# A ring of 22 slots, ten early channels and a later wait between projection and triangle of a pair-update kernel

## The chip, the cores and the metric

The kernel runs on the 8 cores of one Trainium2 chip. All cores run the same program on data of their own; nothing is exchanged between them. The metric is the device time of the slowest core, in microseconds; lower is better.

## The reference

The input is a 384 x 384 x 128 tensor z. Two layers follow each other; the second works row by row on the result of the first. What matters here is the first:

```python
z_n = _layernorm(z, norm_g, norm_b)
a = _linear(z_n, Wa, ba) * jax.nn.sigmoid(_linear(z_n, Wga, bga))
b = _linear(z_n, Wb, bb) * jax.nn.sigmoid(_linear(z_n, Wgb, bgb))
x = jnp.einsum('bijd,bjkd->bikd', a, b)
x = _layernorm(x, normo_g, normo_b)
return z + _linear(x, Wo, bo) * jax.nn.sigmoid(_linear(z_n, Wgo, bgo))
```

For each of 128 channels d, `x` is the product of two 384 x 384 matrices. A core owns 48 of the 384 rows of `a`, `x` and the output, but needs all of `b`.

## The kernel before

Three stages follow each other, each in a block of its own; between two blocks all engines meet at a barrier.

**project** computes `b` for all 147,456 tokens and `a` for the core's own rows. The tokens come in 288 groups of 512. Two groups make one load of z, into `incoming`, a ring of 12 slots of 512 KB. ScalarE and GpSimd normalise a group (counted in `normed_act` and `normed_pool`), TensorE turns and multiplies it, ScalarE takes the sigmoid, and VectorE or GpSimd multiply by the gate into `gated_b`, two buffers of one batch (four groups) each. SP stores each of the 72 batches to `b_scratch` in HBM, channel by channel. The last batch (`store_last`) goes out group by group in four stores, counted in `last_stored`. GpSimd and VectorE write a buffer of `gated_b` only when the store before has landed (`gated_slot`). The last z load is issued with batch 65, so from then on slots of `incoming` come free.

**triangle** forms `x`. A channel of `b` is 128 x 1152 numbers (576 KB): partition p holds tokens 1152 p to 1152 p + 1151. A ring of channels, `b_raw`, lies in `incoming`: 12 slots of z hold `B_RING` = 10 channels. The first 112 partitions (`EARLY_P`) of a channel are complete in HBM once 63 batches are stored. So SP loads these 112 partitions (504 KB) of the first `B_EARLY` = 6 channels already during the projection's last batches, in `load_b_early`, into slots that z no longer needs. In the triangle SP first loads the other 16 partitions (72 KB each, called rests here, line 839), then whole channels (line 836), each as soon as its slot has been multiplied. TensorE takes two channels (a pair) at a time: 12 matmuls (line 910), and three transposes of the pair before (line 921). ScalarE copies and squares, VectorE and GpSimd sum.

**finish** does the layer norm's rest, the second layer and the output. It loads its own data (`fgate`, `fz`) after the triangle.

At the end of its block in the projection SP waits for its stores:

```python
            wait_stored(batches - 1)
            sp.wait_ge(last_stored, 16 * BATCH_G)
```

The order of all DMAs but the program's table loads is the order in which SP's code issues them.

Of the kernel before, what the change touches and what calls it, by code (L numbers as in the profile page):

```python
# [23 lines left out]
GT = 4  # L24
# [31 lines left out]
B_EARLY = 6  # L56
B_RING = LOAD_RING * LOAD_G * GT * D // (LB * L)
# [55 lines left out]
def bass_pair_layers(nc, z_all, z_rows, weights, columns, rows, out):  # L113
# [7 lines left out]
    with ExitStack() as ctx:  # L121
# [34 lines left out]
        with ExitStack() as shorter:  # L156
            incoming = shorter.enter_context(nc.sbuf_tensor("incoming", [P, LOAD_RING * LOAD_G * GT * D], F32))
            b_loaded = [shorter.enter_context(nc.semaphore(f"b_loaded{k}")) for k in range(B_RING)]
            project(nc, z_all, b_dram, gate0_dram, {"weights": weights, "columns": columns, "rows": rows},
                    raw, const, rows_by_token, incoming, b_loaded)  # L160
            triangle(nc, rows_by_token, incoming, b_loaded, b_dram, x_sum, square_sum, const["identity"])
# [10 lines left out]
def project(nc, z_all, b_dram, gate0_dram, given, raw, const, at, incoming, b_loaded):  # L172
# [8 lines left out]

    early_loads = (loads - LOAD_RING) // 2
# [6 lines left out]
    with ExitStack() as ctx:  # L189
# [56 lines left out]
        last_stored = sem("last_stored")  # L246
# [100 lines left out]
        def _(sp):  # L347
# [27 lines left out]
            def load_b_early(d):  # L375
                last_load = loads - LOAD_RING + ((d + 1) * LB * L - 1) // (LOAD_G * GT * D)
                wait_normed(sp, LOAD_G * (last_load + 1))
                sp.dma_start(b_slot(incoming, d)[0:EARLY_P], b_channels(b_dram)[d, 0:EARLY_P])\
# [11 lines left out]
            for n in range(batches):  # L390
# [402 lines left out]
def b_slot(incoming, d):  # L793

    k = d % B_RING
# [3 lines left out]
def triangle(nc, a_then_x, incoming, b_loaded, b_dram, x_sum, square_sum, identity):  # L799
# [4 lines left out]
    with ExitStack() as ctx:  # L804
# [9 lines left out]
        b_raw = [b_slot(incoming, k) for k in range(B_RING)]  # L814
# [13 lines left out]
        sums_cleared = sem("sums_cleared")  # L828
        block = ctx.enter_context(nc.Block())

        @block.sync
        def _(sp):
# [40 lines left out]

# [581 lines left out]
```

## Time and profile before

| | |
|---|---|
| Time, median of 3 runs | 1068.99 us (1068.69 to 1069.05) |
| Span of the profiled execution, slowest core (2) | 1088.2 us |
| Spans of the eight cores in it | 1067.1 to 1088.2 us |
| TensorE busy in the span | 991.5 us, 91% |
| ScalarE | 787.3 us, 72% |
| VectorE | 758.4 us, 70% |
| GpSimd | 725.8 us, 67% |
| DMA, queue of the kernel's own transfers | 265.65 MB, 80.3% of 16 engines |

The profile is of one execution, taken on every core; its page describes the slowest, core 2. The time of a run is the slowest core's, with a little around the span. A span is cut into stretches below; the projection ends near 648 us on core 2, the triangle near 885 us. Engines are named PE (TensorE), ACT (ScalarE), DVE (VectorE), POOL (GpSimd) and SP. A q behind an engine's name is its sequencer, which issues DMAs and waits.

### The profile page before, as it was taken

The page shows a single profiled execution, that of the slowest core. Times are in us where ns is not written, and L with a number is a line of the kernel's source. Part 1 is how long each engine was busy: PE and PEld are TensorE (multiplying, and loading weights), DVE is VectorE, ACT ScalarE, POOL GpSimd, SP SyncE. Part 2 cuts the span into 40 slices and gives each one's busy share as a digit, 9 for nine tenths or more (in the row PEclk, how much of TensorE's full clock was granted, in tenths as well). Part 3 has the DMA queues.
Part 4 walks back from the last instruction along what each step waited for, and adds up shares of the span by engine and source line. Part 5 has one row for each costly group of instructions (what it writes and reads, how often), then busy time and mean ns, then how long its engine had stood idle before and what let it go on. Part 6 is the DMA issues. An engine that isn't in the chain of part 4 may idle for free. (4 is left out here: it accounts for less than half of the span.)

```text
span 1088.2 us, 19553 instructions; the slowest of 8 cores (1067.1 to 1088.2 us)
## 1 busy us (share of the span) xinstructions
PE 991.5 (91%) x5506; PEld 789.0 (73%) x5506; DVE 758.4 (70%) x2082; ACT 787.3 (72%) x1699; POOL 725.8 (67%) x773
## 2 busy tenths in 40 slices
PE   7999999999999999999999977778777769999993
PEld 6999998888888888888888864444444438888882
DVE  7766666999999999999999832222222246788887
ACT  3677777999999999999999972222222225788886
POOL 4766663898899888998889961322222235688885
PEclk9788888999999999999999998999999989999997
DMA  9667676999999999999999869999999955155422
GB/s 254 186 183 171 182 177 177 254 290 293 281 284 280 319 267 288 285 287 301 281 281 291 256 224 279 338 320 339 326 336 330 328 175 188 60 170 157 156 100 116
DMA packets 75226, 266.89 MB, mean 245 GB/s; under 512 B 7025, under 2 KB 25970, under 8 KB 66034
## 3 DMA queue, kind: packets, MB, share of 16 engines
q1 hardware_dynamic: 75122, 265.65, 80.3%
q8 instruction: 47, 0.77, 0.3%
q14 instruction: 57, 0.47, 0.2%
HBM read 171.25 MB, written 94.37 MB: 244 GB/s over the span
## 5 line engine op out<-in xcount | busy, mean ns | idle before, releaser
L676 POOL TENSOR_TENSOR gated_b<-linear,gate 128x512 f32<-128x512 f32 x192 | 248.1, 1292 | 109.6 <-ACT linear L619 78.2
L472 DVE TENSOR_TENSOR zt_low<-ps_zt,zt_high 128x512 fp32r<-128x512 f32 x288 | 198.0, 688 | 55.1 <-ACT zt_high L607 55.1
L439 DVE BATCH_NORM_STATS2 stats<-incoming 128x6 f32<-128x256 f32 x576 | 224.8, 426 | 5.5 <-DMA incoming<-z_all 5.5
L659 POOL TENSOR_TENSOR zn<-incoming,rstd 128x384 f32<-128x384 f32 x252 | 205.1, 829 | 0.0
L910 PE MATMUL ps_x<-incoming,a_then_x 128*48 128x384 f32 x768 | 145.5, 513 | 61.3 <-DMA incoming<-b_scratch 61.0
L613 ACT ACTIVATE gate<-ps_gate,bgb_col 128x512 f32<-128x512 f32 x267 | 185.3, 694 | 8.9 <-PE ps_gate L734 5.1
L607 ACT ACTIVATE zt_high<-ps_zt 128x512 fp32r<-128x512 f32 x288 | 174.4, 606 | 4.8 <-PE ps_zt L726 0.4
L886 POOL TENSOR_TENSOR square_sum<-square_sum,x_square 128x384 f32<-128x384 f32 x64 | 64.6, 1009 | 167.7 <-ACT x_square L872 167.6
L726 PE MATMUL ps_zt<-identity,zn 128*128 128x128 f32 x1152 | 175.7, 276 | 0.4 <-POOL zn L670 0.4
L726 PEld LDWEIGHTS ps_zt<-identity,zn 128*128 128x128 f32 x1152 | 146.6, 143 | 37.0 <-POOL zn L670 0.6
L867 ACT ACTIVATE x_out<-ps_x 128x384 f32<-128x384 f32 x64 | 31.4, 491 | 175.6 <-PE ps_x L910 175.6
L910 PEld LDWEIGHTS ps_x<-incoming,a_then_x 128*48 128x48 f32 x768 | 76.7, 182 | 104.0 <-issue 40.0
L849 DVE COPY a_then_x<-ps_turned 128x288 f32<-128x288 f32 x64 | 29.3, 458 | 171.1 <-ACT x_square L872 171.1
L619 ACT ACTIVATE linear<-ps_lin,bb_col 128x512 f32<-128x512 f32 x182 | 125.9, 692 | 7.0 <-PE ps_lin L734 4.5
L732 PE MATMUL ps_gate<-zt_high,b_low 128*128 128x512 f32 x252 | 120.0, 476 | 0.5 <-DVE a_then_x L485 0.5
L599 ACT ACTIVATE zn<-incoming,rstd 128x128 f32<-128x128 f32 x252 | 103.4, 410 | 0.0
L733 PE MATMUL ps_lin<-zt_low,b_high 128*128 128x512 f32 x252 | 100.4, 398 | 0.0
L734 PE MATMUL ps_gate<-zt_high,b_high 128*128 128x512 f32 x252 | 100.4, 398 | 0.0
L734 PE MATMUL ps_lin<-zt_high,b_high 128*128 128x512 f32 x252 | 100.0, 397 | 0.0
L732 PE MATMUL ps_lin<-zt_high,b_low 128*128 128x512 f32 x252 | 98.8, 392 | 0.0
L733 PE MATMUL ps_gate<-zt_low,b_high 128*128 128x512 f32 x252 | 97.6, 387 | 0.0
L1367 POOL TENSOR_TENSOR y_part<-proj,fgate 128x384 f32<-128x384 f32 x48 | 48.0, 1000 | 38.1 <-DVE proj L1243 38.1
(169 smaller groups left out, 2020.5 us busy)
## 6 DMA issues: line engine op xcount, KB each, us to landing
incoming<-z_all SPq DMA_DIRECT2D x144, 512.0 KB, 10.7
b_scratch<-gated_b SPq DMA_DIRECT2D x71, 1024.0 KB, 7.8
incoming<-b_scratch SPq DMA_DIRECT2D x122, 576.0 KB, 14.4
gate_scratch<-own_gates SPq DMA_DIRECT2D x36, 256.0 KB, 3.9
fgate<-gate_scratch SPq DMA_DIRECT2D x12, 768.0 KB, 7.4
fz<-z_rows SPq DMA_DIRECT2D x12, 768.0 KB, 9.0
out<-result SPq DMA_DIRECT2D x11, 768.0 KB, 3.8
incoming<-b_scratch SPq DMA_DIRECT2D x6, 504.0 KB, 9.1
```

Of the source, the lines that this page charges most:

```text
L439: dve.bn_stats(stats[s % STATS_RING][:, ((g % STATS_G) * GT + t) // 2, :], z_tiles(g)[:, t:t + 2].rearrange("p t c -> p c t")).then_inc(me ...
L472: dve.tensor_tensor(zt_low[g % zt_ring][:], ps_zt[g % turned_ring][:], zt_high[g % zt_ring][:].bitcast(F32), ALU.subtract).then_inc(low_do ...
L607: act.activation(zt_high[g % zt_ring][:], ps_zt[g % turned_ring][:], ACT.Identity).then_inc(high_done, 1)
L613: act.activation(gate[g % gate_slots][:], gate_bank(g)[:], ACT.Sigmoid, bias=const["bgb"][:, 0:1]).then_inc(sigmoid_done, 1)
L619: act.activation(linear[n % linear_slots][:], lin_bank(g)[:], ACT.Identity, bias=const["bb"][:, 0:1]).then_inc(linear_copied, 1)
L659: pool.tensor_tensor(zn[g % zn_ring][:, NORM_ACT:GT], z_tiles(g)[:, NORM_ACT:GT], scale, ALU.mult)\
L676: pool.tensor_tensor(to, linear[of_pool(g) % linear_slots][:], gate[g % gate_slots][:], ALU.mult)\
L726: last = pe.transpose(bank[:, t * P:(t + 1) * P], zn[g % zn_ring][:, t], const["identity"][:])
L732: pe.matmul(bank[:], w_low, zt_high[g % zt_ring][:], start=True, stop=False)
L733: pe.matmul(bank[:], w_high, zt_low[g % zt_ring][:], start=False, stop=False)
L734: return pe.matmul(bank[:], w_high, zt_high[g % zt_ring][:], start=False, stop=True)
L910: last = pe.matmul(ps_x[m % x_ring][e * HALF_P:e * HALF_P + R, 0:L], a_then_x[:, n, :, d], b_raw[d % B_RING][:, n * L:(n + 1) * L], start= ...
```

## The change

The ring of the triangle grows from 10 to 22 slots: ten in `incoming` as before, twelve in `b_more`, a buffer of the triangle's own, which lies in memory that the projection's buffers had. Ten channels instead of six are loaded in their first 112 partitions in the projection, at places written out in `EARLY_AT` (batches before the end, channel). Four more (10 to 13) are loaded in the same part at the triangle's start, before the last stores have landed. The wait for `last_stored` moves from the projection's end into the triangle, to SP and to ScalarE. The rests are loaded in three DMAs instead of one for each channel: ScalarE issues those of channels 0 and 1, and of 2 to 9; SP that of 10 to 13.

```diff
-B_EARLY = 6
-B_RING = LOAD_RING * LOAD_G * GT * D // (LB * L)
+B_EARLY = LOAD_RING * LOAD_G * GT * D // (LB * L)
+B_MORE = 12
+B_RING = B_EARLY + B_MORE
+
+MORE_EARLY = 4
+EARLY_AT = ((-5, 0), (-5, 1), (-5, 2), (-4, 3), (-4, 4), (-3, 5), (-3, 6), (-2, 7), (-2, 8), (-2, 9))
...
-                if n == early_loads:
+                if n == batches + EARLY_AT[0][0] - 1:
                     wait_stored(early_batches)
+                for before_end, d in EARLY_AT:
+                    if n == batches + before_end:
+                        load_b_early(d)
                 if n < batches - 1:
                     store(n)
                 else:
                     store_last()
-
-                for d in range(2 * (n - early_loads), 2 * (n - early_loads + 1)):
-                    if 0 <= d < B_EARLY:
-                        load_b_early(d)
             wait_stored(batches - 1)
-            sp.wait_ge(last_stored, 16 * BATCH_G)
...
+        more = sb("b_more", [P, B_MORE * LB * L])
+        b_raw = [first_b_slot(incoming, k) for k in range(B_EARLY)] + [first_b_slot(more, k) for k in range(B_MORE)]
...
+        def rest(part):
+            return (slice(0, PAIR), slice(PAIR, B_EARLY), slice(B_EARLY, B_EARLY + MORE_EARLY))[part]
+
+        def channels_of(slots, channels):
+            return slots[EARLY_P:, channels.start * LB * L:channels.stop * LB * L]\
+                .rearrange("p (d c) -> p d c", c=LB * L)
+
+        def rows_of(channels):
+            return b_view[channels, EARLY_P:].rearrange("d p c -> p d c")
...
-            for d in range(B_EARLY):
-                sp.dma_start(b_raw[d][EARLY_P:], b_view[d, EARLY_P:]).then_inc(b_loaded[d], 16)
-            for d in range(B_EARLY, D):
+            for d in range(B_EARLY, B_EARLY + MORE_EARLY):
+                sp.dma_start(b_raw[d][0:EARLY_P], b_view[d, 0:EARLY_P]).then_inc(b_loaded[d], 16)
+            sp.wait_ge(last_stored, 16 * BATCH_G)
+            sp.dma_start(channels_of(more, slice(0, MORE_EARLY)), rows_of(rest(2))).then_inc(rest_loaded[2], 16)
+            for d in range(B_EARLY + MORE_EARLY, D):
                 load_b(d)
...
+            act.wait_ge(last_stored, 16 * BATCH_G)
+            for part in range(2):
+                act.dma_start(channels_of(incoming, rest(part)), rows_of(rest(part))).then_inc(rest_loaded[part], 16)
             act.wait_ge(banks_cleared, x_ring)
...
-                loads = d // B_RING + (2 if d % B_RING < B_EARLY else 1)
-                pe.wait_ge(b_loaded[d % B_RING], loads * 16)
+                pe.wait_ge(b_loaded[d % B_RING], (d // B_RING + 1) * 16)
+                for part in range(3):
+                    if rest(part).start <= d < rest(part).stop:
+                        pe.wait_ge(rest_loaded[part], 16)
```

How SP's DMAs stand around the seam before, from the last z loads to the finish's first load (`b_scratch` is `b` in HBM; 128x2048 is the store of a batch, 112x1152 an early load, 16x1152 a rest, the two branches are the end of one block and the start of the next):

```order
L351 DMA incoming<-z_all 128x1024 x2
L355 DMA b_scratch<-gated_b 128x2048 x2
L378 DMA incoming<-b_scratch 112x1152 x2
L355 DMA b_scratch<-gated_b 128x2048
L378 DMA incoming<-b_scratch 112x1152 x2
L355 DMA b_scratch<-gated_b 128x2048
L378 DMA incoming<-b_scratch 112x1152 x2
L355 DMA b_scratch<-gated_b 128x2048 x2
L362 DMA b_scratch<-gated_b 128x512 x4
L189 UNCONDITIONAL_BRANCH
L831 UNCONDITIONAL_BRANCH
L839 DMA incoming<-b_scratch 16x1152 x6
```

And after, the same place of SP's program (`b_more` is the ring's second part; 16x4x1152 is the rest of four channels in one DMA):

```order
L380 DMA incoming<-b_scratch 112x1152 x3
L357 DMA b_scratch<-gated_b 128x2048
L380 DMA incoming<-b_scratch 112x1152 x2
L357 DMA b_scratch<-gated_b 128x2048
L380 DMA incoming<-b_scratch 112x1152 x2
L357 DMA b_scratch<-gated_b 128x2048
L380 DMA incoming<-b_scratch 112x1152 x3
L357 DMA b_scratch<-gated_b 128x2048
L364 DMA b_scratch<-gated_b 128x512 x4
L192 UNCONDITIONAL_BRANCH
L842 UNCONDITIONAL_BRANCH
L850 DMA b_more<-b_scratch 112x1152 x4
```

Three early loads instead of none stand between the last two whole stores, and ahead of each of the three stores before stands one more than before. The triangle begins with four early parts in place of six rests. Right behind them on SP stand the one rest load and eight whole loads that need no slot to come free.

ScalarE's program at the triangle's start, after the change; before it, the row behind the second branch was the first copy of `x_out`:

```order
L613 ACTIVATE gate<-ps_gate,bgb_col 128x512
L192 UNCONDITIONAL_BRANCH
L875 UNCONDITIONAL_BRANCH
L889 DMA incoming<-b_scratch 16x2x1152
L889 DMA incoming<-b_scratch 16x8x1152
L880 ACTIVATE x_out<-ps_x 128x384 x2
```

Two DMAs stand ahead of ScalarE's first copy, where none stood.

## Rows read from the trace of the kernel before

**Rows 1.** Spans and mean granted clock of the cores.

```profile
core 2: 1088.2 us, clock 0.951
...
core 7: 1067.1 us, clock 0.983
```

**Rows 2.** Busy time by stretch: core 2, then core 7.

```profile
core 2: us, PE busy (x) PEld busy (x) DVE busy (x) ACT busy (x) POOL busy (x), PEclk, DMA share, GB/s
40.00:200.00 160.00, 159.22 (x794) 146.37 (x793) 107.57 (x314) 120.68 (x250) 99.50 (x121) 0.83 0.71 181
...
40.00:200.00 160.00, 158.88 (x884) 143.50 (x883) 121.20 (x352) 136.21 (x283) 114.55 (x136) 1.00 0.74 211
```

**Rows 3.** The same columns, core 2, the projection's last batches.

```profile
612.00:638.00 26.00, 26.00 (x146) 21.63 (x144) 16.60 (x36) 25.71 (x53) 23.50 (x25) 1.00 0.94 270
```

**Rows 4.** The same, the triangle: core 2 twice, then core 7.

```profile
660.00:680.00 20.00, 17.26 (x92) 8.96 (x90) 4.61 (x10) 5.76 (x13) 5.06 (x5) 0.91 0.98 308
680.00:860.00 180.00, 136.58 (x759) 75.95 (x757) 47.06 (x102) 48.36 (x101) 51.49 (x51) 0.99 1.00 331
...
660.00:840.00 180.00, 135.92 (x762) 76.53 (x758) 46.74 (x102) 48.48 (x100) 51.18 (x51) 1.00 1.00 332
```

**Rows 5.** Waits, 640 to 886 us: who for whom, us in total, times, longest.

```profile
ACT x_out L867 <- PE ps_x L910: 175.6, 64, 13.5
...
PE ps_x L910 <- DMA incoming<-b_scratch: 61.0, 54, 9.8
```

**Rows 6.** TensorE by time, the last two pairs: start, us, instructions.

```profile
877.27 2.21 PE L910 MATMUL ps_x<-incoming,a_then_x 128*48 128x384 f32 x12
...
880.08 2.21 PE L910 MATMUL ps_x<-incoming,a_then_x 128*48 128x384 f32 x12
```

**Rows 7.** SP's issues in order of time, around the seam, and the next stage's first.

```profile
641.92 0.34 SPq L355 DMA_DIRECT2D b_scratch<-gated_b  x1
643.88 4.10 SPq L362 DMA_DIRECT2D b_scratch<-gated_b  x4
652.42 2.63 SPq L839 DMA_DIRECT2D incoming<-b_scratch  x6
...
885.81 0.32 SPq L1055 DMA_DIRECT2D fgate<-gate_scratch  x1
```

**Rows 8.** Busy time by stretch around the seam, core 2, columns as in rows 2.

```profile
638.00:643.00 5.00, 5.00 (x28) 4.16 (x27) 2.29 (x4) 4.49 (x9) 2.73 (x3) 1.00 0.21 87
643.00:650.00 7.00, 3.03 (x13) 2.09 (x12) 1.61 (x3) 3.01 (x5) 2.57 (x2) 0.89 0.72 278
650.00:653.00 3.00, 0.00 (x0) 0.00 (x0) 0.40 (x2) 0.00 (x0) 0.59 (x2) 0.50 0.03 10
653.00:657.00 4.00, 1.16 (x4) 0.57 (x6) 1.87 (x5) 0.00 (x0) 0.18 (x1) 0.50 0.72 133
```

**Rows 9.** SP's waits for DMAs at the seam: core 2 and its times, then core 7.

```profile
SPq L410 <- DMA b_scratch<-gated_b: 3.9, 1, 3.9
...
L410 SPq EVENT_SEMAPHORE  x2: 28/1944/3861, 648.0 to 651.9; - x2
...
SPq L410 <- DMA b_scratch<-gated_b: 3.5, 1, 3.5
```

**Rows 10.** The whole loads: count, KB each, median us to landing.

```profile
incoming<-b_scratch SPq DMA_DIRECT2D x122, 576.0 KB, 14.4
```

**Rows 11.** The rests (L839): ns to issue, first and last issue, landing.

```profile
L839 SPq DMA_DIRECT2D incoming<-b_scratch x6: 318/416/420, 652.4 to 654.6; - x6
...
DMA to landing us min/median/max: 2.6/3.2/3.4
```

**Rows 12.** The last normalising instructions of GpSimd and ScalarE, in order of time.

```profile
636.54 1.61 POOL L659 TENSOR_TENSOR zn<-incoming,rstd 128x384 f32<-128x384 f32 x2
...
638.36 0.39 ACT L599 ACTIVATE zn<-incoming,rstd 128x128 f32<-128x128 f32 x1
```

**Rows 13.** GpSimd's longest wait in the list of waits, 560 to 640 us.

```profile
POOL gated_b L676 <- DMA b_scratch<-gated_b: 5.9, 5, 1.4
```

More of the change, by code:

```diff
@@ L158, in bass_pair_layers @@
             b_loaded = [shorter.enter_context(nc.semaphore(f"b_loaded{k}")) for k in range(B_RING)]
+            last_stored = shorter.enter_context(nc.semaphore("last_stored"))
             project(nc, z_all, b_dram, gate0_dram, {"weights": weights, "columns": columns, "rows": rows},
-                    raw, const, rows_by_token, incoming, b_loaded)
-            triangle(nc, rows_by_token, incoming, b_loaded, b_dram, x_sum, square_sum, const["identity"])
+                    raw, const, rows_by_token, incoming, b_loaded, last_stored)
+            triangle(nc, rows_by_token, incoming, b_loaded, last_stored, b_dram, x_sum, square_sum, const["identity"])
         finish(nc, z_rows, gate0_dram, rows_by_token, x_sum, square_sum, out, const)
@@ L169, with project @@
 ROWS_SIZE = sum(copies for _, copies in ROWS) * D
-def project(nc, z_all, b_dram, gate0_dram, given, raw, const, at, incoming, b_loaded):
+def project(nc, z_all, b_dram, gate0_dram, given, raw, const, at, incoming, b_loaded, last_stored):
     batch = BATCH_G * GROUP
@@ L180, in project @@
     loads = groups // LOAD_G
-    early_loads = (loads - LOAD_RING) // 2
     early_batches = EARLY_P * LB * L // batch
@@ L377, in load_b_early @@
                 wait_normed(sp, LOAD_G * (last_load + 1))
-                sp.dma_start(b_slot(incoming, d)[0:EARLY_P], b_channels(b_dram)[d, 0:EARLY_P])\
+                sp.dma_start(first_b_slot(incoming, d)[0:EARLY_P], b_channels(b_dram)[d, 0:EARLY_P])\
                     .then_inc(b_loaded[d], 16)
@@ L790, in b_channels, with first_b_slot, triangle @@
     return b_dram.rearrange("d (p c) -> d p c", p=P)
-def b_slot(incoming, d):
-    k = d % B_RING
+def first_b_slot(incoming, k):
     return incoming[:, k * LB * L:(k + 1) * LB * L]
-def triangle(nc, a_then_x, incoming, b_loaded, b_dram, x_sum, square_sum, identity):
+def triangle(nc, a_then_x, incoming, b_loaded, last_stored, b_dram, x_sum, square_sum, identity):
     b_view = b_channels(b_dram)
@@ L812, in sem @@
             return ctx.enter_context(nc.semaphore(name))
-        b_raw = [b_slot(incoming, k) for k in range(B_RING)]
         x_out = [sb(f"x_out{k}", [P, L]) for k in range(out_ring)]
         x_square = [sb(f"x_square{k}", [P, L]) for k in range(2)]
+        more = sb("b_more", [P, B_MORE * LB * L])
+        b_raw = [first_b_slot(incoming, k) for k in range(B_EARLY)] + [first_b_slot(more, k) for k in range(B_MORE)]
         ps_x = [ps(f"ps_x{k}") for k in range(x_ring)]
@@ L828, in triangle @@
         sums_cleared = sem("sums_cleared")
+        rest_loaded = [sem(f"rest_loaded{k}") for k in range(3)]
         block = ctx.enter_context(nc.Block())
+        def rest(part):
[5 more added lines that the diff above has]
+            return b_view[channels, EARLY_P:].rearrange("d p c -> p d c")
         @block.sync
```

1 line of the change is left out of this document (removed).

## The prediction

> **What bounds the kernel now.** I read the cores' spans first, then the busy time by stretch, then the engines' waits and the order of time around the seam between projection and triangle. The profiled execution spans 1088.2 us on core 2, 19.2 us over the median of the runs, 1068.99. Core 7's span, 1067.1, lies near the median [rows 1]. The stretch 40 to 200 us shows why: core 2 was granted 0.83 of TensorE's clock there, core 7 all of it [rows 2]. That is the projection, far from the change. From 600 us on the two cores look alike but for an offset of some 18 us, so I take durations from core 2, check the largest on core 7, and put the difference on the median.
>
> The part of the program that the change touches has two bounds. In the projection's tail ScalarE is busy 25.71 of 26 us [rows 3]. In the triangle it is the DMA: from 680 to 860 us the engines' share is 1.00 at 331 GB/s, and core 7 gives 1.00 and 332 [rows 4]. TensorE is busy 136.58 of 180 us [rows 4], and its one wait is for loads: 61.0 us in 54 places [rows 5]. Where its data are there, a pair of channels takes it 2.81 us (877.27 to 880.08) [rows 6]. 64 such pairs are 180 us; the loads take a good 220. So the triangle ends when the last load lands plus a fixed 6 us (880.08, the last pair, to 885.81, the next stage's first issue) [rows 6, 7]. The question for each edit is only when the stream of loads ends.
>
> Where is that stream not running? Between 638 and 643 us the DMA share is 0.21, between 643 and 650 it is 0.72, between 650 and 653 it is 0.03, and from 653 to 657 it moves only 133 GB/s [rows 8]. The hole at 650 has an owner: SP waits 3.9 us for the last stores (3.5 us on core 7) [rows 9], from 648.0 on, and issues its next load at 652.42 [rows 7].
>
> **The change part by part.** The bytes are the same in all, so I count what the triangle's stream must carry and when it may start.
>
> (a) *The wait moves.* SP no longer waits for the last stores at the projection's end. It still waits there for the stores before them. The last of these was issued at 641.92 [rows 7], and the list of SP's waits has no entry for it: its one wait for a DMA is that for the last stores [rows 9]. So it is no new stall, unless loads put ahead of it delay it (d). SP's first load of the triangle moves from 652.4 to about 648.5: **-3.9 us**. Behind the moved wait on SP stand the rest load of channels 10 to 13 and then every whole load; ahead of it are four loads of 504 KB, which are 6.2 us of stream, longer than the 3.9 us waited. ScalarE takes over the other wait and two issues; behind them is its first copy of x, which stood idle 13.5 us for TensorE anyhow [rows 5]. Nothing of that reaches the end.
>
> (b) *Fewer bytes behind the seam.* Before, the triangle issues 122 whole channels of 576 KB [rows 10] and six rests of 72 KB, and the tail six loads of 504 KB. Now it issues 114 whole ones, four of 504 KB (3.5 channels) and 14 rests. That is 4.5 channels less without the rests. A channel is 589,824 bytes, at 331 GB/s 1.78 us [rows 4]: **-8.0 us**.
>
> (c) *Eight more rests.* A rest touches only 16 partitions. Its bytes at the stream's rate would take 0.22 us. But the six of before were issued from 652.4 to 654.6 and landed 2.6 to 3.4 us after issue, so from 655.0 to 658.0: 3.0 us for five intervals, 0.60 us each [rows 11]. In that stretch the DMA share is 0.72 at 133 GB/s, less than half the rate per busy share of the stream [rows 8]. So eight more cost between 1.8 and 4.8 us. Ten of the 14 now come from ScalarE's queue and run beside the large loads of SP's queue, which can fill some of it; four stand in SP's own line. I take 0.40 each, **+3.2 us**.
>
> The Trainium skill ("SBUF — State Buffer", Door 1: The DMA port swizzle) says that a transfer's rate depends on how many of 16 ports its partitions reach, at 27.2 GB/s each; the last 16 partitions reach four, so 109 GB/s or 0.68 us a rest (an estimate from that page). The trace's 0.60 us is near it and stands in the sum. By the page's figure with nothing hidden (c) would be +5.4 us, by the plain bytes +1.8 us. It is the rule that speaks most against this change; the first rival below is that case, worked out from rows.
>
> (d) *Four more loads in the projection's tail.* They don't vanish. At the stream's rate they are 4 x 1.56 = 6.2 us, at the tail's mixed rate of 270 GB/s 4 x 1.91 = 7.6 us [rows 3, 4]. Idle DMA time in the tail is 3.95 us from 638 to 643 (share 0.21) and 1.96 us from 643 to 650 (0.72) [rows 8], 5.9 in all. What does not fit pushes the last stores, and so the stream, back: 0.3 to 1.7 us, and up to 3.7 if the second hole can't be used. I take **+1.0 us**. Do they find the hole? The last three wait for the last groups to be normalised, which is GpSimd's and ScalarE's work: the last such instruction ends at 638.15 on GpSimd and at 638.75 on ScalarE [rows 12]. So they are issued some 3 us before the store at 641.92 and don't hold it on SP's queue. Ahead of each of the three stores before that one stands one early load more than now.
>
> That can make these stores land up to 1.9 us later. GpSimd already waits for such stores, 5.9 us in five places from 560 to 640, the longest 1.4 [rows 13]. The list has no wait of ScalarE's in that stretch, so the slack of the gate's slots covers it. I cost it at nothing; without cover it is some 1.9 us.
>
> (e) *The ring of 22 slots.* SP's wait for a free slot goes further ahead, so more loads are outstanding. With ten slots the DMA share was already 1.00, so a deeper queue has nothing to fill: 0.
>
> (f) *TensorE's start.* Pairs 0 to 4 wait for the rests, the next two for the third rest load. It starts a few us earlier or later than now; with 2.81 us a pair against 3.56 us for its loads it has over 40 us in hand over the triangle. 0.
>
> Sum: -3.9 - 8.0 + 3.2 + 1.0 = **-7.7 us**, so 1068.99 - 7.7 = **1061.3 us**. Bounds: with the rests at 1.8 and the tail at 0 it is -10.1 (1058.9); with 4.8 and 3.7 it is -3.4 (1065.6).
>
> **The rivals.**
> *Rests at their full price, none hidden.* Their packets sit at the head of each engine's line and hold the large loads too. (c) becomes +4.8 and (d) its 1.7: -5.4, 1063.6. For it: 133 GB/s at a share of 0.72. Against it: two queues now share the engines. It lies inside the forecast's bounds; I give it 20% as a case of its own.
> *No change.* The tail has no room: the four loads at 1.91 us each go wholly on top, the rests at 4.8, and the seam's gain is used up: -3.9 - 8.0 + 4.8 + 7.6 = +0.5, 1069.5. Against it stand the 3.95 us at share 0.21. 7%.
> *Slower.* More loads outstanding slow the stream itself. While the queue filled, 660 to 680 us, it ran at 308 GB/s [rows 4], 1.91 us a channel; if the 114 whole loads ran so, the kernel loses 114 x 0.13 = 14.8 us and ends near 1076. It decides from 1.85 us a channel on (7.7 / 114 = 0.07 more). Against it: loads landed 14.4 us after issue in the median [rows 10], eight deep already, and the rate held at 331. 5%.
> *More than forecast.* After the rests, whole loads also came slowly at first (the 308 GB/s stretch); with the stream started under cover of the four early parts that may shrink: up to 3 us more, 1057. 9%.
>
> **How the numbers follow.** The forecast has 59%, the rests' rival 20%, more than forecast 9%, no change 7%, slower 5%. The range from 1058.0 to 1065.8 takes in both bounds of the sum and leaves out the two last cases and most of "more": some 8 in 10. A measurement of this kernel can tell about 0.2%, 2.1 us, from no change. Faster by more than that: 0.88; within it: 0.07; slower: 0.05.
>
> **What would show it.** (a) SP's wait at the projection's end gone and its first triangle load within 1 us of its last store's issue. (b) 114 whole loads at 331 GB/s. (c) the rests landing 5 to 8 us after their wait, with a dip in GB/s while they run. (d) a share near 0.9 where 638 to 643 us showed 0.21, and the last stores landing at most 2 us later after their issue. (e, f) TensorE without DMA waits for the first 15 to 25 pairs, then the old rhythm, and a last pair that starts 7 to 8 us earlier measured from the projection's end. I would be wrong if ScalarE showed waits in the tail, if the stream's rate fell under 325 GB/s, or if the rests took over 1 us each.

## The result: half the gain that was forecast

The kernel after takes 1065.69 us, the median of 5 runs (1063.62 to 1065.92); before, 5 runs on the same chip gave 1068.99 (1067.65 to 1069.50). The ratio is 0.9965, with a 95% interval of 0.9953 to 0.9977: 3.7 us less, 2.5 to 5.0. The forecast was 7.7 less. The sign is right; about half of the size is missing.

The spans after, and the cores' clock:

```profile
core 1: 1058.0 us, clock 0.975
...
core 5: 1063.8 us, clock 0.970
```

All eight cores lie between 1058.0 and 1063.8 us; before, the shortest span, core 7's, was 1067.1, and the slowest core's clock was lower [rows 1]. So I compare durations at the seam, not positions.

SP's waits after, on core 5, from 590 to 700 us:

```profile
SPq L192 <- DMA b_scratch<-gated_b: 4.5, 1, 4.5
```

This answers to the 3.9 us at L410 [rows 9]. The wait for the four last stores is gone, and at the end of the same block SP now waits 4.5 us for the store before them. SP's program there, by time (start, us, instruction):

```profile
618.68 3.78 SPq L380 DMA_DIRECT2D incoming<-b_scratch  x3
624.79 0.34 SPq L357 DMA_DIRECT2D b_scratch<-gated_b  x1
626.77 3.91 SPq L364 DMA_DIRECT2D b_scratch<-gated_b  x4
635.73 1.78 SPq L850 DMA_DIRECT2D b_more<-b_scratch  x4
637.57 0.80 SPq L852 DMA_DIRECT2D b_more<-b_scratch  x1
638.41 6.32 SPq L847 DMA_DIRECT2D b_more<-b_scratch  x8
```

and ScalarE's:

```profile
637.57 1.02 ACTq L889 DMA_DIRECT2D incoming<-b_scratch  x2
651.26 0.49 ACT L880 ACTIVATE x_out<-ps_x 128x384 f32<-128x384 f32 x1 [22.34 <-PE ps_x L928]
```

The first row of SP's program is the last three early loads (the third of them goes out at 622.15). The whole store that was issued at 624.79 landed at 635.30, 10.5 us later. The ten early loads of this core took 9.4 to 12.2 us each to land, and the last three landed at 628.4, 631.3 and 632.7, all after the store was issued. SP's first load of the triangle goes out at 635.73, 5.1 us after the issue of the last small store ended its row at 630.68; before, that distance on core 2 was 4.4 us [rows 7]. So on this core the moved wait brought nothing.

Busy time by stretch, core 5, the columns of rows 2:

```profile
605.00:634.00 29.00, 23.89 (x126) 19.36 (x125) 11.72 (x17) 23.23 (x45) 19.75 (x19) 0.96 0.99 307
634.00:637.00 3.00, 0.00 (x0) 0.00 (x0) 1.06 (x3) 0.00 (x0) 0.77 (x2) 0.50 0.38 145
637.00:643.00 6.00, 0.00 (x0) 0.00 (x0) 1.21 (x4) 0.00 (x0) 0.00 (x0) 0.50 0.91 236
643.00:652.00 9.00, 4.11 (x12) 1.30 (x12) 0.00 (x0) 0.49 (x1) 0.00 (x0) 0.50 1.04 178
652.00:655.00 3.00, 0.01 (x2) 0.04 (x2) 0.00 (x0) 0.00 (x0) 0.00 (x0) 0.50 0.99 141
655.00:661.00 6.00, 6.00 (x25) 2.56 (x27) 0.73 (x2) 0.98 (x2) 0.69 (x1) 0.65 1.02 401
661.00:680.00 19.00, 19.00 (x111) 9.91 (x107) 6.64 (x15) 6.61 (x14) 7.47 (x8) 1.00 1.00 331
680.00:850.00 170.00, 137.40 (x774) 76.49 (x774) 47.60 (x104) 50.11 (x104) 52.10 (x52) 1.00 1.00 335
```

The tail is full now (0.99 at 307 GB/s, against the share of 0.21 in its hole before [rows 8]). Behind it stands a smaller hole of 3 us, and then 12 us in which the engines are wholly busy and move only 178 and 141 GB/s. That stretch ends when the last rest lands: 655.59. The large loads pay with the rests: the fourth 504 KB part, issued at 637.03 ahead of every rest, landed only 16.9 us later, where the first took 5.1. Then 401 GB/s follow for 6 us, in which a part of the loss comes back. The stream then runs at 331 to 335 GB/s, as before [rows 4].

The loads by kind (count, KB each, median us from issue to landing):

```profile
b_scratch<-gated_b SPq DMA_DIRECT2D x71, 1024.0 KB, 7.5
b_more<-b_scratch SPq DMA_DIRECT2D x64, 576.0 KB, 20.7
incoming<-b_scratch SPq DMA_DIRECT2D x50, 576.0 KB, 20.7
...
b_more<-b_scratch SPq DMA_DIRECT2D x4, 504.0 KB, 9.0
b_scratch<-gated_b SPq DMA_DIRECT2D x4, 256.0 KB, 6.5
...
incoming<-b_scratch ACTq DMA_DIRECT2D x1, 576.0 KB, 16.9
b_more<-b_scratch SPq DMA_DIRECT2D x1, 288.0 KB, 18.0
incoming<-b_scratch ACTq DMA_DIRECT2D x1, 144.0 KB, 9.3
```

There are 114 whole loads, as forecast, and with more of them outstanding each takes 20.7 us instead of 14.4 [rows 10]. The rests land 9.3 to 18.0 us after issue; alone at the head of the line they took 2.6 to 3.4 [rows 11].

Waits of core 5, 630 to 890 us:

```profile
ACT x_out L880 <- PE ps_x L928: 168.8, 64, 22.3
...
PE ps_x L928 <- DMA incoming<-b_scratch: 37.8, 20, 18.2
...
PE ps_x L928 <- DMA b_more<-b_scratch: 17.3, 21, 1.4
```

TensorE starts later, waits 18.2 us once and makes up for it; its waits for loads in the two buffers are 55.1 us, against 61.0 [rows 5]. Its last pairs still follow the loads:

```profile
852.85 2.21 PE L928 MATMUL ps_x<-b_more,a_then_x 128*48 128x384 f32 x12 [0.85 <-DMA b_more<-b_scratch]
...
855.66 2.21 PE L928 MATMUL ps_x<-b_more,a_then_x 128*48 128x384 f32 x12
```

GpSimd's waits for stores in the tail are no more in total than they were, though the longest is longer (560 to 640 us; before 5.9, 5, 1.4 [rows 13]):

```profile
POOL gated_b L676 <- DMA b_scratch<-gated_b: 3.7, 3, 2.1
```

In most of the runs that follow one die (four cores) or both ran at a lower granted clock and took longer, so whole times are not compared there: beside the seam's clock of the next section stands the mean span of the dies that were not disturbed, with its standard error, against the kernel before on the same chip.

### The profile page after: what moved, and what is told of

It reads as the page before. It is cut to its first block and busy times, and to the rows that moved or that the text cites. A ratio compares the mean times of both kernels' runs of the same rounds, so it can differ in the third digit from the quotient of the medians.

```text
span 1063.8 us, 19561 instructions; the slowest of 8 cores (1058.0 to 1063.8 us)
## 1 busy us (share of the span) xinstructions
PE 973.6 (92%) x5506; PEld 770.5 (72%) x5506; DVE 756.8 (71%) x2082; ACT 787.5 (74%) x1699; POOL 726.6 (68%) x773
## 5 line engine op out<-in xcount | busy, mean ns | idle before, releaser
L726 PE MATMUL ps_zt<-identity,zn 128*128 128x128 f32 x1152 | 172.2, 272 | 0.5 <-POOL zn L670 0.5
L726 PEld LDWEIGHTS ps_zt<-identity,zn 128*128 128x128 f32 x1152 | 144.1, 141 | 36.9 <-POOL zn L670 0.7
L928 PE MATMUL ps_x<-incoming,a_then_x 128*48 128x384 f32 x360 | 70.1, 524 | 38.2 <-DMA incoming<-b_scratch 37.8
L928 PE MATMUL ps_x<-b_more,a_then_x 128*48 128x384 f32 x408 | 75.1, 501 | 17.4 <-DMA b_more<-b_scratch 17.3
L928 PEld LDWEIGHTS ps_x<-incoming,a_then_x 128*48 128x48 f32 x360 | 35.3, 184 | 60.6 <-issue 36.0
## 6 DMA issues: line engine op xcount, KB each, us to landing
b_more<-b_scratch SPq DMA_DIRECT2D x64, 576.0 KB, 20.7
incoming<-b_scratch SPq DMA_DIRECT2D x50, 576.0 KB, 20.7
```

The lines of the kernel that those rows point to most:

```text
L726: last = pe.transpose(bank[:, t * P:(t + 1) * P], zn[g % zn_ring][:, t], const["identity"][:])
L928: last = pe.matmul(ps_x[m % x_ring][e * HALF_P:e * HALF_P + R, 0:L], a_then_x[:, n, :, d], b_raw[d % B_RING][:, n * L:(n + 1) * L], start= ...
```

## A clock for the seam

One core is one case: SP's first load came 0.96 us after the last store's issue on one core and 5.58 us on another. So from each profile I take six times on each of its eight cores, with the issue of the last small store as zero, and average over the cores:

- S: the time the last whole store takes from issue to landing (a duration)
- F: SP's first load of the triangle is issued
- M: TensorE's first matmul of the triangle starts
- C14: 113 loads are still to land; channels 0 to 14 are in, in all kernels but the two that put whole loads between rests
- C28: 99 loads are still to land
- L: the last load has landed

From C28 on all kernels do the same at 1.76 to 1.80 us a load, so an edit's worth at the seam is its C28. L adds 99 loads whose rate varies by 0.02 to 0.03 us between profiles of one kernel, so it carries 2 to 3 us of noise. C28 scatters over the cores of one profile with a standard deviation of 0.7 to 2.2 us, and its means differ by up to 0.9 us between the four profiles of before; the stretch from F to C14 is steadier, 23.1 to 23.5 us in those four.

| kernel | S | F | M | C14 | C28 | L |
|---|---|---|---|---|---|---|
| before, 4 profiles: mean | 4.1 | 3.8 | 7.2 | 27.1 | 52.0 | 229.1 |
| before, 4 profiles: range | 4.0-4.2 | 3.7-4.2 | 7.0-7.6 | 26.9-27.7 | 51.6-52.5 | 228.0-230.6 |
| after (timed run's profile) | 8.2 | 3.3 | 14.8 | 25.4 | 49.3 | 223.8 |
| after, another chip | 8.3 | 3.4 | 15.0 | 25.0 | 49.8 | 227.0 |

C28 comes 2.2 to 2.7 us earlier, not 8.7 (the forecast's 7.7 with the 1.0 of (d) left out, which lies ahead of the zero or in S). The table splits what is missing. F is 0.4 to 0.5 us earlier, not 3.9, and core by core it follows the store: on all 16 cores of the two profiles of after, S less F is 4.8 to 4.9 us, while S runs from 5.8 to 10.5 us; before, S is 3.9 to 4.4 us on all cores and F does not go with it. From F to C14 it takes 22.1 and 21.6 us against 23.3; with (b) and (c) as forecast, it would be 23.3 - 8.0 + 3.2 = 18.5.

I had two theories, for two holes. **W**: the early loads in front of the last whole store delay it, and SP, which waits for that store at the end of the block, stands there instead. **R**: the rests are slow because they reach 16 partitions only, and they hold the large loads with them. Rivals of R: it is their source in HBM or their count (**S**), two queues side by side hinder each other (**T**), or one large DMA of many rests is slow (**Q**). **D**: the deeper ring also speeds up the stream; after's own profile has 1.76 us a load, before's 1.80.

At the seam the DMA decides and not TensorE, so its clock holds on every core. The spans beside it carry, besides their errors, some 1 us of choice in what is left out as disturbed (1.5 us for the rests elsewhere). They are second witnesses, and C28 is the first.

## Experiments on the ring: does it do anything?

The kernel before with the ring of 22 slots and nothing else:

```diff
+B_MORE = 12
-B_RING = LOAD_RING * LOAD_G * GT * D // (LB * L)
+B_FIRST = LOAD_RING * LOAD_G * GT * D // (LB * L)
+B_RING = B_FIRST + B_MORE
```

> The kernel before with one edit: the ring of 22 slots (ten in incoming, twelve in a buffer of the triangle's own); six early channels, the rests and the wait as before. Theory D (a deeper queue streams faster): the whole loads take 1.75 to 1.76 us each as in the changed kernel instead of 1.79, so 3 to 4.5 us less, about 1065. Theory of the prediction (the queue was full with ten slots, e = 0): 1069, within 1 us of before, and 1.79 us a load.

> The ring of 22 alone, once more, now with before and changed kernel on the same chip. Theory D: 1.76 us a load and 3 us less than before. Theory of the prediction: before's rate within 0.005 us a load and the same time within 1 us.

Controls on the same chip as the second run, the kernel before and the changed kernel as they are:

> The kernel before, unchanged, profiled on the chip of the three that follow. From the last store's issue to the last channel's landing 228 to 230.5 us on the mean of the cores, 1.78 to 1.80 us a whole load.

> The changed kernel, unchanged, on the chip of its neighbours. All theories: 0.3% to 0.4% faster than before. From the last store to the last channel 223 to 225 us on the mean of the cores, and 2 to 3 us between the fastest and the slowest core, because SP's first load comes 1 to 5.6 us after the last store. Theory D (the deeper queue streams faster): 1.76 us a load against before's 1.79 on this chip; theory of the prediction: the same rate as before on this chip.

| kernel | C28 | L | us a load, last 99 | span, undisturbed dies |
|---|---|---|---|---|
| ring only, first chip | 51.4 | 227.8 | 1.78 | 1070.0 ± 0.6 (before 1071.5 ± 0.6) |
| ring only, second chip | 53.4 | 230.6 | 1.79 | 1067.6 ± 0.5 |
| before, second chip | 52.0 | 229.1 | 1.79 | 1067.8 ± 0.2 |
| changed, second chip | 49.8 | 227.0 | 1.79 | 1063.7 ± 0.3 |

D falls: on the second chip all three kernels stream at 1.79 us a load. The 1.76 of after's first profile is not of the ring's making; the changed kernel did not repeat it. The ring alone is worth nothing that these runs can tell; its later C28 on the second chip comes for the most part from F (4.6 against 3.7 us), which lies ahead of anything that the ring could do. The changed kernel's gain is there again on another chip, 4.1 us on undisturbed dies. By whole times on that chip it gave a ratio of 0.998 with an interval of 0.984 to 1.012, and the ring alone 1.011 (1.005 to 1.017); single runs of the unchanged kernel there lie from 1071 to 1181 us, so I take nothing from either.

## Experiments on the rests: why do they cost double?

First the changed kernel with its 14 rests as 14 DMAs, on the same two queues (ring of 20), as a control for the next; it also tests Q.

```diff
-            for part in range(2):
-                act.dma_start(channels_of(incoming, rest(part)), rows_of(rest(part))).then_inc(rest_loaded[part], 16)
+            for d in range(B_EARLY):
+                act.dma_start(b_raw[d][EARLY_P:], b_view[d, EARLY_P:]).then_inc(rest_loaded[d], 16)
```

> The changed kernel with the 14 rests as 14 DMAs of 72 KB, ten from ScalarE and four from SP, instead of three large ones (and a ring of 20 slots, not 22). It is the control for the next one. Theory R (the rests' destination, 16 partitions, is what holds them): no change, 1064.5 to 1066.5, and the stretch from SP's first load of the triangle to the landing of channel 13 stays near 20 us. Rival Q (the eight packets in a row that one large DMA puts on each engine do the harm): that stretch shrinks by 4 us or more.

Then the same DMAs, each to another block of 16 partitions of a spare buffer. The first 14 channels are multiplied over 112 partitions, so part of their sum is left out.

```diff
+        def elsewhere(d):
+            width = P - EARLY_P
+            return spare[d % 8 * width:(d % 8 + 1) * width, d // 8 * LB * L:(d // 8 + 1) * LB * L]
...
-                act.dma_start(b_raw[d][EARLY_P:], b_view[d, EARLY_P:]).then_inc(rest_loaded[d], 16)
+                act.dma_start(elsewhere(d), b_view[d, EARLY_P:]).then_inc(rest_loaded[d], 16)
```

> As the control with 14 separate rests, same bytes read from the same places of HBM, but each rest is written to another block of 16 partitions of a spare buffer; the first 14 channels are multiplied over 112 partitions only, so a part of their sum is left out. Theory R (the 16 partitions written to are the limit): the slow stretch after the seam shrinks by 6 to 9 us, about 1057 to 1060. Rival S (reading what was stored last, or reading 72 KB from one spot, is slow) and rival T (two queues in alternation are slow): as the control, 1065 to 1066.

Then all rests on SP's queue, two at a time with a whole load behind them, which takes ScalarE's queue out (T) and spreads them:

```diff
+            for d in range(0, B_EARLY + MORE_EARLY, PAIR):
+                for k in range(d, d + PAIR):
+                    sp.dma_start(b_raw[k][EARLY_P:], b_view[k, EARLY_P:]).then_inc(rest_loaded[k], 16)
+                load_b(B_EARLY + MORE_EARLY + d // PAIR)
```

> The changed kernel with all 14 rests on SP's queue, two at a time, each pair followed by one whole load; ScalarE issues none. Theory R: the rests still write 16 partitions, but whole loads between them keep the other partitions' way busy, so 3 to 6 us of the slow stretch go, about 1060 to 1063. Rival T (two queues in alternation are slow): 6 to 9 us go. Rival S (source): no change, 1065 to 1066.

Then the one that weighs most: three DMAs with the bytes of the three rest loads (144, 576 and 288 KB), at the same places of the same queues, but each over all 128 partitions of a spare buffer. Again the first 14 channels leave out 16 partitions of their sum.

```diff
-            sp.dma_start(channels_of(more, slice(0, MORE_EARLY)), rows_of(rest(2))).then_inc(rest_loaded[2], 16)
+            sp.dma_start(spare[:, LB * L:LB * L + LB * L // 2], b_view[1, :, 0:LB * L // 2]).then_inc(rest_loaded[2], 16)
...
-            for part in range(2):
-                act.dma_start(channels_of(incoming, rest(part)), rows_of(rest(part))).then_inc(rest_loaded[part], 16)
+            act.dma_start(spare[:, LB * L + LB * L // 2:LB * L + LB * L * 3 // 4], b_view[1, :, LB * L // 2:LB * L * 3 // 4])\
+                .then_inc(rest_loaded[0], 16)
+            act.dma_start(spare[:, 0:LB * L], b_view[0]).then_inc(rest_loaded[1], 16)
```

> The changed kernel (ring of 20) in which the three rest loads are replaced by three loads of the same size, 144, 576 and 288 KB, each over all 128 partitions of a spare buffer, from the same queues at the same places; the first 14 channels are multiplied over 112 partitions, so a part of their sum is left out. Theory R (a rest's 16 partitions are what holds it): from SP's first load of the triangle to channel 14 landed 15 to 17 us instead of 22, and channel 28 lands 5 to 6 us earlier after the last store than in the changed kernel, near 44. Rivals (two queues in alternation; reading right behind the last stores): 20 to 22 us, near 49.

| kernel | F | C14 | F to C14 | C28 | L | span, undisturbed die |
|---|---|---|---|---|---|---|
| rests apart | 3.1 | 25.5 | 22.4 | 50.1 | 225.7 | 1067.4 ± 0.7 (before 1071.5 ± 0.6) |
| rests elsewhere | 2.5 | 21.6 | 19.1 | 46.6 | 222.7 | 1065.9 ± 1.3 |
| rests between | 2.5 | 30.8 | 28.3 | 49.0 | 225.1 | 1066.8 ± 0.5 |
| over all partitions | 2.0 | 18.2 | 16.2 | 43.2 | 219.2 | 1063.8 ± 1.5 (before 1070.8 ± 0.5) |

Q falls: apart, the rests cost the same (22.4 us from F to C14, against 22.1 and 21.6 in three DMAs). T falls: from one queue C28 is only about 1 us earlier, of which 0.6 is F's. (C14 is late in that kernel because by then five whole loads are in, not one.) The 3 to 6 us that I had expected of whole loads between the rests did not come either. S in its form of a slow source falls too: to other partitions the same source is 3.3 us quicker from F to C14, though not by the 6 to 9 us that I had expected of R.

The last row keeps the two queues and the three large DMAs and gives the rests' bytes all partitions: the stretch from F to C14 takes 16.2 us instead of 22.1. Of these 5.9 us, 3.3 come from the destination alone, as the run with the rests' own source shows. The other 2.6 may come from each rest's being narrow or from its source rows, which differ in this run; that is not separated. Its stretches on core 5 (columns as above):

```profile
634.00:640.00 6.00, 0.00 (x0) 0.00 (x0) 2.27 (x6) 0.00 (x0) 0.77 (x2) 0.70 0.88 289
640.00:646.00 6.00, 0.00 (x0) 0.00 (x0) 0.00 (x0) 0.00 (x0) 0.00 (x0) 0.50 1.03 254
646.00:652.00 6.00, 4.87 (x16) 2.08 (x18) 0.00 (x0) 0.49 (x1) 0.00 (x0) 0.50 1.02 361
```

The stretch of 178 and 141 GB/s is gone, and the fourth 504 KB part lands after 9.9 us instead of 16.9. C28 is 8.8 us ahead of before. From the terms it would be more: -8.0 of bytes, -0.5 for the rests (14 at the 0.22 us of their bytes, 3.1, in place of six at 0.60, 3.6 [rows 11]) and -1.8 of F (3.8 to 2.0), so -10.3. With this one fault gone, a gain of the forecast's size is there.

The packets in the traces show where the time went. In the steady stream (700 to 800 us, core 5 after) a packet of 4608 bytes takes 178 ns in the median. From 643 to 652 us ScalarE's queue, which carries only rests, shows 435 ns, and SP's queue, where most of the packets are those of large loads, 421 ns; nine in ten there take over 300. With the bytes over all partitions SP's take 284 ns from 640 to 646 us and are back at 178 from 646 to 652. So the large loads' own packets grow slow while the rests run.

Last, a check of the size. `EARLY_P = 96` makes each rest 32 partitions, twice the bytes. It runs on the kernel with both waits moved and two more early loads (next section), which is its control.

```diff
-EARLY_P = 112
+EARLY_P = 96
```

> Both waits moved, two parts in the triangle, and an early load covers 96 partitions, so each of the twelve rests covers 32 (144 KB). Theory R (what counts is how many partitions a rest spreads over): a rest of twice the bytes takes about the same time, so its cost over its bytes halves, 2 to 3 us less for twelve, and the tail carries 0.74 MB less (up to 2 us earlier last stores) while the stream after the seam carries that much more (2.2 us). Channel 28 lands 44.5 to 46.5 us after the last store, against 47.2 with 112 partitions and 52 before; 1 to 2 us less on the clock than with 112. Rival (the cost goes by the number of bytes in the rests): twelve rests of twice the size cost twice as much, channel 28 at 50 us or later.

> The version with both waits moved, two parts in the triangle and 112 partitions, as the neighbour of the run with 96: channel 28 lands 47 us after the last store, 5 us before the kernel before, and 5 to 7 us less on the clock.

F to C14 is 21.9 us against the control's 21.6, C28 47.1 against 47.2, the spans 1065.7 ± 1.0 and 1065.0 ± 0.9. Neither number on record came: not 44.5 to 46.5 us, as I had expected, and not the 50 us or more of a price by bytes. But side by side they say that a stretch with rests of twice the bytes takes the same time when these reach twice the partitions; the 720 KB that it carries more would be 2.2 us at the stream's rate.

At the height of the trouble, 1-us stretches of core 5 after read:

```profile
652.00:653.00 1.00, 0.00 (x0) 0.00 (x0) 0.00 (x0) 0.00 (x0) 0.00 (x0) 0.50 1.06 115
653.00:654.00 1.00, 0.00 (x0) 0.00 (x0) 0.00 (x0) 0.00 (x0) 0.00 (x0) 0.50 1.00 111
```

and with the rests apart, also core 5, the rate stays there for 6 us:

```profile
650.00:656.00 6.00, 6.00 (x29) 2.78 (x27) 0.82 (x2) 1.45 (x3) 0.77 (x1) 0.75 1.01 115
```

That is near the rate of the six rests that ran by themselves before, 72 KB in 0.60 us or 123 GB/s [rows 11]. By the Trainium skill ("SBUF — State Buffer", Door 1: The DMA port swizzle) partitions 112 to 127 reach four of 16 ports and partitions 96 to 127 eight, at 27.2 GB/s each, so an estimate from that page is 109 GB/s for a rest and twice that for one of 32 partitions. This case's traces are near it: 111 to 115 GB/s, and the same stretch for twice the bytes.

## Experiments on the wait: where did the 3.9 us go?

W comes first: six loads in the tail as before, at the places of before, and eight parts in the triangle; all else is the changed kernel. If W holds, the last whole store lands as early as before and F is small.

```diff
-EARLY_AT = ((-5, 0), (-5, 1), (-5, 2), (-4, 3), (-4, 4), (-3, 5), (-3, 6), (-2, 7), (-2, 8), (-2, 9))
+EARLY_AT = ((-5, 0), (-5, 1), (-4, 2), (-4, 3), (-3, 4), (-3, 5))
...
-            for d in range(B_EARLY, B_EARLY + MORE_EARLY):
+            for d in range(len(EARLY_AT), B_EARLY + MORE_EARLY):
```

> The changed kernel with only six early loads in the projection's tail, two with each of the three batches 67 to 69 as before; the 504 KB parts of channels 6 to 9 are issued in the triangle, ahead of those of 10 to 13. Theory W (the four extra loads hold the second last store, and SP waits for that one instead): SP's first triangle load comes 0.5 to 1.2 us after the last store's issue on all eight cores (1.0 to 5.6 in the changed kernel), the second last store lands in 4.0 to 4.5 us again; the four loads cost the stream 6 us in their new place, so the time is that of the changed kernel or up to 3 us more, 1065 to 1068. Rival (the early loads have nothing to do with it): the first load stays 1 to 5.6 us behind.

Then the changed kernel with the wait for the whole stores moved into the triangle as well, to the same two engines:

```diff
-            wait_stored(batches - 1)
...
+        def wait_all_stored(engine):
+            before_last = GROUPS // BATCH_G - 1
+            for k in range(BATCH_RING):
+                engine.wait_ge(stored[k], 16 * len(range(k, before_last, BATCH_RING)))
+            engine.wait_ge(last_stored, 16 * BATCH_G)
```

> The changed kernel, and the wait for the stores before the last ones moved into the triangle too, to SP ahead of its rest load and to ScalarE. Theory W: SP's first triangle load comes 0.5 to 1.2 us after the last store's issue on every core although the second last store still lands late, the dip in the DMA's GB/s before it goes, and the slowest core gains what it lost there, 2 to 4 us: 1061.5 to 1063.5. Rival (the engines are busy then anyway, the loads only queue): under 1 us, 1065.

The kernel before on that chip:

> The kernel before, unchanged, profiled on the chip of the three that follow, as their measure core by core. All theories: SP's first triangle load 3 to 5 us after the issue of the last store, channel 28 landed some 52 us and the last channel some 230 us after it, 1.79 to 1.80 us a whole load.

| kernel, one chip | S | F | F to C14 | C28 | span, undisturbed die |
|---|---|---|---|---|---|
| before | 4.1 | 3.7 | 23.2 | 51.6 | 1065.4 ± 0.3 |
| six in the tail | 4.1 | 1.0 | 29.5 | 54.8 | 1067.9 ± 0.3 |
| both waits moved | 6.8 | 0.9 | 22.3 | 47.9 | 1062.4 ± 0.3 |
| both moved, two more early | 7.6 | 0.9 | 21.4 | 47.3 | 1060.2 ± 0.5 |

With six loads in the tail the store lands after 4.1 us and F is 0.95 or 0.96 on all eight cores. SP on core 5:

```profile
626.91 4.10 SPq L364 DMA_DIRECT2D b_scratch<-gated_b  x4
631.60 1.75 SPq L850 DMA_DIRECT2D incoming<-b_scratch  x4
633.39 3.02 SPq L850 DMA_DIRECT2D b_more<-b_scratch  x4
```

So W is shown from the side of the loads; the second run shows it from the side of the wait: S stays long and F is 0.9 all the same. It is worth 1.4 to 1.9 us of C28, less than the 2.4 of F; that stores and loads then share the engines may be why, which no run separates. The span is 3.0 us less than before's on that chip.

Six in the tail also prices the rests once more. From F to C28 it carries the bytes of before, only with 14 rests instead of six, and F to C14 takes 6.2 us longer. That eats the 2.7 us which the wait gave, and the kernel is slower than before, by 2.5 ± 0.4 us of span. As the changed kernel is 4.1 us below before, on another chip, that is some 6.6 us over it, where I had expected at most 3. It is the change without its one good part, the loads in the tail.

With nothing waiting for stores at the block's end, fewer loads are wanted behind them. The last kernel of the table has 2 in place of 4:

```diff
-MORE_EARLY = 4
+MORE_EARLY = 2
```

> As the run with both waits moved, but only channels 10 and 11 in two parts in the triangle; 12 and 13 are whole loads. Two rests fewer. Theory R (each rest costs 0.4 us or more over its bytes): 0.5 to 1.5 us less than with four, 1060.5 to 1063, if the two parts still cover the wait for the last stores; if they don't, up to 1 us more. The recorded prediction's price of a rest (0.4, of which 0.22 are its bytes): 0.4 us less, not to be told apart.

> The version with both waits moved and two parts in the triangle, once more, for its time. Theory W and R: SP's first load 0.9 us after the last store on all cores, channel 28 some 47 us and 4.5 us earlier than before; 5 to 7 us less than before on the clock, 2 to 3 less than the changed kernel, 1062 to 1064. Rival (lost again in the stream): as the changed kernel, 3.5 us less than before.

The same with all rests on SP between whole loads, and one with eight loads in the tail, the parts of channels 8 and 9 in the triangle and none more:

> A version meant to beat both: both waits for stores moved into the triangle, two parts there instead of four, and the twelve rests on SP's queue in pairs, each pair followed by a whole load. Theory W and R together: SP's first load within 1 us of the last store on all cores, 222 to 223.5 us from there to the last channel, so 6 to 7 us less than before, 1062 to 1063. Rival (what is saved at the seam comes back in the stream): as the changed kernel, 1065.

```diff
-MORE_EARLY = 2
-EARLY_AT = ((-5, 0), (-5, 1), (-5, 2), (-4, 3), (-4, 4), (-3, 5), (-3, 6), (-2, 7), (-2, 8), (-2, 9))
+MORE_EARLY = 0
+EARLY_AT = ((-5, 0), (-5, 1), (-5, 2), (-4, 3), (-4, 4), (-3, 5), (-3, 6), (-2, 7))
...
-            for d in range(B_EARLY, B_EARLY + MORE_EARLY):
+            for d in range(len(EARLY_AT), B_EARLY):
```

> Both waits moved; eight early loads in the tail, the parts of channels 8 and 9 in the triangle, all others whole: ten rests instead of 12. Theory R and W: two rests fewer give 1.2 us and two loads more behind the last store cost 3.1, less what the tail no longer overflows by (up to 2): channel 28 lands 47 to 49 us after the last store, so at best the time of the version with two more parts, at worst 2 us over it. The recorded prediction's prices (a rest 0.4 us, overflow 1.0): 2 us over it.

> The kernel before, unchanged, profiled on the chip of its neighbours: channel 28 51.5 to 52.5 us after the last store, SP's first load after 3.1 to 5 us.

| kernel | S | F | C14 | C28 | L | span less before's, same chip |
|---|---|---|---|---|---|---|
| two more early, 3 profiles | 7.6-8.2 | 0.9-1.0 | 22.3-22.6 | 47.1-47.3 | 222.2-223.1 | -5.2 ± 0.6, -3.4 ± 1.3, -6.3 ± 1.3 |
| two more early, rests between | 8.7 | 0.9 | 28.0 | 49.4 | 225.6 | -4.9 ± 0.6 |
| eight in the tail | 4.5 | 0.9 | 23.2 | 48.2 | 224.3 | -3.9 ± 0.6 |
| changed | 8.2-8.3 | 3.3-3.4 | 25.0-25.4 | 49.3-49.8 | 223.8-227.0 | -4.1 ± 0.4 |

In the first row the three differences are of three groups of runs, the first on one chip and the others on a second.

Two more early is the best version that leaves nothing out of the result: its three C28 lie within 0.2 us of each other and 2.0 to 2.7 ahead of the changed kernel's. The spans point the same way, but with their errors they do not show that it is faster than the changed kernel; that stays open. With the rests between, L came at 225.6 and not at the 222 to 223.5 that I had expected. Eight in the tail does nearly as well with a store that is hardly delayed (4.5 us): the last two loads of the tail bring about 1 us of their 3.1. Two more rests take some of the rest, and the delayed stores perhaps more; no run separates the two.

## Why the prediction was right in sign and wrong in size

**(a), the wait: this step failed.** It said: "It still waits there for the stores before them [...] So it is no new stall, unless loads put ahead of it delay it (d)." They did. (d) then asked what the early loads do to GpSimd and the gate's slots, and to the stream, but not to SP, which had just been left waiting for that very store. S went from 4.1 to 8.2 us, and F improved by 0.4 to 0.5 us on average instead of 3.9. On core 5 the last three early loads are issued 6.1 to 2.6 us ahead of that store (618.68 to 622.15, and 624.79): by time they "don't hold it on SP's queue", but none of the three, 1.5 MB in all, has landed when it is issued. My sign for it, SP's first load within 1 us of its last store's issue, came on two cores of eight.

**(b), fewer bytes: right.** 114 whole loads, 331 to 335 GB/s, and with the rests over all partitions C28 is 8.8 us earlier.

**(c), the rests: this term was mis-sized.** The forecast had 0.40 us for each of eight more, +3.2 in all, and 4.8 as its upper bound. From F to C14 the changed kernel takes 22.1 and 21.6 us, before takes 23.3; -8.0 of bytes leaves +6.3 to +6.8, beyond the bound: 0.8 for each of the eight, or 0.7 for each of all 14 if before's six are put at their 0.60. Six in the tail gives 6.2 us above the rests' bytes of 1.8, or 1.0 each. The bound came from six rests that ran alone at 0.60 each [rows 11]. Mixed with large loads they cost more than that. I had hoped that the large loads would fill some of it; instead their own packets took 421 ns and not 178 while the rests ran. A reading was wrong too: 133 GB/s at a share of 0.72 is 185 per full share, 0.56 of the stream's 331 and not less than half; nothing in the sum hung on it. The rests' landing "5 to 8 us after their wait" was 9 to 18. My rival with the full price was the nearest case in kind; at 1063.6 us it lay between the forecast and the result.

**(d), the tail: right in what it gave to the stream, wrong in whom it hurt.** The share there is 0.99, ScalarE waits 0.4 us in all, GpSimd 3.7 us for stores. The last store lands 4.3 to 7.4 us after issue, by core, instead of 2.9 to 4.4; I had said at most 2 later, and the slowest is 3.0 later. The +1.0 us is not seen ahead of that store: on the cores of full clock it is issued at 629.7 us on average, and at 630.8 before on the same chip (six cores each); on another chip, with the same ten early loads and both waits moved, at 630.3 against 630.4 (four cores each). The loads' cost came behind it, by way of S.

**(e), the ring: right.** Nothing that can be told, on two chips. **(f), TensorE's start: right that it costs nothing.** It starts 7.6 us later after the last store than before (14.8 against 7.2), waits 18.2 and 3.8 us for its first two pairs on core 5, and still ends with the loads.

That 1065.69 us lies just inside the stated 1058.0 to 1065.8 is luck: (c) was beyond its bound, and the loss of (a) was in no bound at all.

The sum with the measured terms: -0.4 (a) - 8.0 (b) + 6.5 (c) = -1.9 at C28, where -2.2 to -2.7 was measured. The clock said -3.7 (-2.5 to -5.0), and the spans on the other chip -4.1. So some 1 to 2 us of the gain lie outside this sum. The earlier issue of the last store, 1.1 us in the first comparison above, may be a part, and the rate of the last 99 loads varies enough to hold the whole; I leave it open. Not settled either: what the delayed store costs in itself, and how much of the rests' price falls on the rests and how much on the loads between them.

## What to carry to other kernels

When a wait is moved, look at the wait that stays beside it, and ask whether the same change makes its event later; here loads issued 6.1 to 2.6 us before a store were still under way when it was issued. Splitting a load so that its last few partitions come separately buys an early start but pays per split, here 0.7 to 1.0 us each for 72 KB, three to five times the 0.22 us of its bytes; make the late part reach as many partitions as can be, or as few channels as needed. And price a small transfer in the company in which it will run, since what one costs alone, here 0.60 us, was a lower bound.

## What the runs showed of the hardware

- Transfers into 16 partitions hold others back: with 14 of them among large loads, core 5 moved 178 and 141 GB/s in 12 us at a busy share of 0.99 and more. With the same bytes over 128 partitions the same stretch ran at 254 to 361. Packets of 4608 bytes on SP's queue, most of them of large loads, took 421 ns beside the rests, in place of 178.
- Twelve rests of 144 KB into 32 partitions each took the seam no longer than twelve of 72 KB into 16 (21.9 and 21.6 us from F to C14).
- More loads outstanding changed only how long each takes to land, not the rate: on one chip 14.4 us with 10 slots and 20.8 to 20.9 with 22, and 1.79 us a load with both.
- A store of 1 MB landed 4.1 us after issue where the DMA share before it was 0.21, and after 8.2 us on average (5.8 to 10.5) behind three loads of 504 KB, the last issued 2.6 us before it.
